# Scores of two pairs in one run, six buffers, and other changes to a two-pass attention kernel

### What is the reference?

```python
def _ln(t, g, b, eps=EPS_LN):
    mu = jnp.mean(t, axis=-1, keepdims=True)
    var = jnp.var(t, axis=-1, keepdims=True)
    return (t - mu) * jax.lax.rsqrt(var + eps) * g + b
...
xs = jnp.transpose(x, (0, 2, 3, 1)).reshape(b, n, c)     # x: (8, 256, 128, 128), n = 16384
qk_in = xs + pos
q = proj(qk_in, Wq, bq)                                  # 8 heads of 32
k = proj(qk_in, Wk, bk)
v = proj(xs, Wv, bv)
k = _ln(k, gK[None, :, None, :], bK[None, :, None, :])
v = _ln(v, gV[None, :, None, :], bV[None, :, None, :])
scores = jnp.einsum('bhnd,bhne->bhde', k, v) / n
out = jnp.einsum('bhnd,bhde->bhne', q, scores)
out = out.transpose(0, 2, 1, 3).reshape(b, n, c)
out = out + out
out = _ln(out, g_ln, b_ln)
...
x = x + _L0_conv_ref(_gn(x), ...)                        # _gn: group norm, 32 groups
```

### Which lines change?

Scores run for two pairs at a time in every second pair, over six instead of four key and value buffers. Tables are loaded per pair into three buffers. VectorE inverts both roots (32 values) and GpSimd multiplies the inverses. Fourteen instead of eighteen groups are normalised before the first pass, three of them instead of eight by VectorE, and three tiles per group instead of two during it. The second half's statistics are aggregated in two steps. Seven groups instead of four are prefetched for the second pass. The ends of both passes are ordered anew.

```diff
-KVR = 4
+KVR = 6
+TABR = 3
-EARLY = 18
-LATE = 2
-DVE_EARLY_AT = {2: 1, 3: 3, 5: 5, 7: 7, 8: 9, 10: 11, 12: 13, 13: 15}
+EARLY = 14
+LATE = 3
+DVE_EARLY_AT = {4: 3, 8: 7, 12: 11}
+FIRST_PART = 28
-NRE = 4
+NRE = 7
...
+            for p in range(PAIRS):
+                if p >= TABR:
+
+                    sp.wait_ge(kv_evac, p - TABR + 1)
+                sp.dma_start(kvtab[p % TABR][:, :, KN:KV], vrow_pair[p].unsqueeze(0).broadcast_to([P, 2, KN])
+                             ).then_inc(tab_loaded[p % TABR], 16)
...
+                    from_part = from_part[:, FIRST_PART * 6 - 3:GROUPS * 6]
                 dve.memset(spacer[:], 0.0)
-                dve.bn_aggr(mv[:, c, :], stats[:, c].rearrange("p g s -> p (g s)")).then_inc(gn_dve, 1)
+                dve.bn_aggr(mv[:, c, :], from_part).then_inc(gn_dve, 1)
+
+            def aggregate_part():
+
+                dve.wait_ge(stats_done, GROUPS + FIRST_PART)
+                dve.memset(spacer[:], 0.0)
+                dve.bn_aggr(mv_part[:], stats[:, 1, 0:FIRST_PART].rearrange("p g s -> p (g s)")).then_inc(part_ready, 1)
...
-            def std_product(p):
+            def inverse(p):
 
                 dve.wait_ge(std_ready, p + 1)
-                dve.tensor_tensor(stdprod[:, p % KVR, :].rearrange("p (t h) -> p t h", t=2), std_of(p, 0), std_of(p, 1),
-                                  ALU.mult).then_inc(prod_ready, 1)
-
-            def inverse(p):
-
-                dve.wait_ge(prod_ready, p + 1)
-                dve.reciprocal(factor[:, p % KVR, :], stdprod[:, p % KVR, :]).then_inc(factor_ready, 1)
+                dve.reciprocal(rstd[:, p % KVR, :], std_places(p)).then_inc(inverse_ready, 1)
...
                 p = PAIRS - 2
                 evacuate(p)
-                std_product(p - 2)
                 inverse(p - 2)
                 sum_squares(p - 1)
-                std_product(p - 1)
-                inverse(p - 1)
-                scale_last_v(p - 1)
                 sum_squares(p)
                 evacuate_tiles(p + 1)
-                std_product(p)
+                inverse(p - 1)
                 inverse(p)
                 sum_tiles(p + 1)
-                scale_last_v(p)
-                std_product(p + 1)
                 inverse(p + 1)
                 scale_last_v(p + 1)
...
             def scale_v(p):
 
+                pool.wait_ge(inverse_ready, p + 1)
+                pool.tensor_tensor(factor_of(p), rstd_of(p, 0), rstd_of(p, 1), ALU.mult).then_inc(factor_ready, 1)
                 pool.wait_ge(factor_ready, p + 1)
...
-                    if t == 0 and p >= 4:
-                        scores(p - 4)
+                    if t == 0 and p >= KVR and p % 2 == 0:
+                        scores(p - KVR)
+                        scores(p - KVR + 1)
+                    if t == 0 and p == PAIRS - 1:
+                        scores(p - KVR + 1)
+                        scores(p - KVR + 2)
...
-            pe.wait_ge(stats_done, 2 * GROUPS - 3)
-            keep_clock(6, 5)
+            pe.wait_ge(stats_done, 2 * GROUPS - 8)
+            keep_clock(14, 5)
             group_norm_sums(1)
-            keep_clock(7, 5)
-
-            pe.wait_ge(lo1_first, 1)
+            keep_clock(3, 5)
+
+            pe.wait_ge(gn_act, 2)
             for j in range(CH):
                 pe.matmul(ps[:, 4 + j, :], zero16[:], zero16[:, 0:1].broadcast_to([P, 512]), start=True, stop=False,
                           skip_group_check=True)
+
+            pe.matmul(ps[:, 5, 0:KV], zero16[:], wkv_hi[:, 0, :], start=False, stop=False, skip_group_check=True)
+            pe.wait_ge(lo1_first, 1)
...
-                if p < PAIRS - 2:
-                    keep_clock(2, (0, 2, 6)[(PAIRS - 3) % KVPS])
+                    keep_clock(5, (0, 2, 6)[(PAIRS - 3) % KVPS])
+                if p == PAIRS - 3:
+                    keep_clock(5, (0, 2, 6)[(PAIRS - 3) % KVPS])
...
             transpose_back(GROUPS - 2)
             keep_clock(4, 1)
-            transpose_back(GROUPS - 1)
+
+            for b in range(2):
+                pe.wait_ge(z_last, b + 1)
+                for t in range(2):
+                    for c in range(CH):
+                        mm = pe.transpose(half_ps[b][:, c, t * W:(t + 1) * W], z[1][:, 2 * b + t, c * P:(c + 1) * P], ident)
+                mm.then_inc(last_turned, 1)
+                if b == 0:
+                    keep_clock(3, 1)
```

More of the change, by code:

```diff
@@ L99, in build @@
         wkv_lo = sb("wkv_lo", [P, CH, KV], F16)
-        kvtab = [sb(f"kvtab{i}", [P, GTILES, 2 * C]) for i in range(2)]
+        kvtab = [sb(f"kvtab{i}", [P, 2, 2 * C]) for i in range(TABR)]
         kadd = sb("kadd", [P, KN])
@@ L128, in build @@
         mv = sb("mv", [P, CH, 2])
+        mv_part = sb("mv_part", [P, 2])
         gmean = sb("gmean", [P, CH])
@@ L162, in build @@
         s_masked = sq[1][:, 0:CH * P].rearrange("p (j d) -> p j d", j=CH)
+        sprime = sq[1][:, CH * P:CH * P + CH * (P + 1)].rearrange("p (j d) -> p j d", j=CH)
         z = [s[:].rearrange("p (t c) -> p t c", t=GTILES) for s in sq[0:2]]
+        m_hi, m_lo = (sq[2][:, i * C:(i + 1) * C].bitcast(F16).rearrange("p (m c) -> p m c", m=2) for i in range(2))
+        otab = sq[2][:, 2 * C:3 * C]
         wout = [flat(t)[:, 0:CH * GPIX].rearrange("p (c t) -> p c t", c=CH) for t in kv[0:2]]
-        first_again = [kvtab[i // 2][:].rearrange("p (h t) c -> p h (t c)", h=2)[:, i % 2, :]
-                       .rearrange("p (c t) -> p c t", c=CH) for i in range(NRE)]
+        first_again = [flat(t).rearrange("p (c t) -> p c t", c=CH)
+                       for t in (kvtab[1], kvtab[2], kvtab[0], kv[4], kv[5], kv[2], kv[3])]
         parts = xr[:].bitcast(F16).rearrange("p c g (s t) -> p c g s t", s=2)
@@ L188, in build @@
         t_ps = [ps[:, 4 + 2 * i:6 + 2 * i, :] for i in range(2)]
+        half_ps = [ps[:, 2 + b, :].rearrange("p (c t) -> p c t", c=CH) for b in range(2)]
         gn_ps = ps[:, 4, 0:2 * CH]
@@ L207, in std_places, with rstd_of, factor_of @@
             return kv[p % KVR][:].rearrange("p t (h d) -> p (t h) d", d=DK)[:, :, NR]
-        def std_of(p, a):
-            return kv[p % KVR][:, :, a * C:(a + 1) * C].rearrange("p t (h d) -> p t h d", d=DK)[:, :, :, NR]
+        def rstd_of(p, a):
+            return rstd[:, p % KVR, :].rearrange("p (t a h) -> p t a h", t=2, a=2)[:, :, a, :]
+        def factor_of(p):
+            return factor[:, p % KVR, :].rearrange("p (t h) -> p t h", t=2)
         def late_tiles(g):
@@ L242, in build @@
         vrow_stored = sem("vrow_stored")
-        tab_loaded = [sem(f"tab_loaded{i}") for i in range(2)]
+        tab_loaded = [sem(f"tab_loaded{i}") for i in range(TABR)]
         reloaded = [sem(f"reloaded{i}") for i in range(NRE)]
@@ L267, in build @@
         stats_done = sem("stats_done")
+        part_ready = sem("part_ready")
+        part_placed = sem("part_placed")
         gn_dve = sem("gn_dve")
@@ L306, in build @@
         z_act = sem("z_act")
-        z_dve = sem("z_dve")
+        last_obn = sem("last_obn")
+        last_var = sem("last_var")
+        last_std = sem("last_std")
+        last_rstd = sem("last_rstd")
+        z_last = sem("z_last")
+        last_turned = sem("last_turned")
         t_ready = sem("t_ready")
@@ L346, in _ @@
             sp.wait_ge(kadd_filled, 1)
[L347 to L352, removed]
+            for p in range(PAIRS):
[3 more added lines that the diff above has]
+                             ).then_inc(tab_loaded[p % TABR], 16)
             def reload(g):
                 if g < NRE:
-                    sp.wait_ge(kv_evac, PAIRS if g >= 2 else PAIRS - 2)
+                    if g < TABR:
+                        sp.wait_ge(kv_evac, PAIRS - TABR + g + 1)
+                    else:
+                        sp.wait_ge(scored, (59, 60, 63, 64)[g - TABR])
                 else:
@@ L379, in _ @@
                 sp.wait_ge(last_ready, c + 1)
[L380 to L383, removed]
+                sp.dma_start(y_group[last - 1][:, c, :], x_again(last - 1)[:, c, :]).then_inc(last_stored, 16)
+            for b in range(2):
+                px = slice(b * GPIX // 2, (b + 1) * GPIX // 2)
+                sp.wait_ge(last_ready, CH + CH * (b + 1))
+                sp.dma_start(y_group[last][:, :, px], x_again(last)[:, :, px]).then_inc(last_stored, 16)
+            sp.wait_ge(stored[0], (GROUPS // 2 - 1) * 16)
             sp.wait_ge(stored[1], (GROUPS // 2 - 1) * 16)
-            sp.wait_ge(last_stored, CH * 16)
+            sp.wait_ge(last_stored, (CH + 2) * 16)
         @block.vector
@@ L401, in group_mean, with place_part @@
                 dve.wait_ge(stats_done, GROUPS * (c + 1))
+                from_part = stats[:, c].rearrange("p g s -> p (g s)")
+                if c == 1:
+                    dve.wait_ge(part_placed, 1)
+                    from_part = from_part[:, FIRST_PART * 6 - 3:GROUPS * 6]
                 dve.memset(spacer[:], 0.0)
```

(108 more changed lines are left out.)

48 lines of the change are left out of this document (21 added, 27 removed).

### Where does the old version spend its time?

How to read it: one execution, slowest core, us unless ns; L and a number is a source line. 1 busy time by engine, 2 the same in 40 slices (tenths; PEclk the granted TensorE clock), 3 DMA queues, 4 the chain that set the end, 5 groups by cost and what they waited for, 6 DMA issues and landing times.

```text
span 413.3 us, 7857 instructions; the slowest of 8 cores (411.3 to 413.3 us)
## 1 busy us (share of the span) xinstructions
PE 349.8 (85%) x2918; PEld 227.0 (55%) x2918; DVE 357.8 (87%) x763; ACT 289.4 (70%) x559; POOL 225.4 (55%) x190
## 2 busy tenths in 40 slices
PE   3311506999999999999999999987999999999982
PEld 3310102455554555545555455546899999999971
DVE  0988998799999999999999999984788888888884
ACT  1043986688777787777877777541399999999992
POOL 1541685366555665556655566520056666666673
PEclk9955765899999999999999999995999999999996
DMA  7999982132323323233232332433369999999944
GB/s 204 318 330 320 328 287 79 32 98 68 100 59 91 82 70 100 56 93 78 71 100 58 92 79 72 100 102 103 103 188 293 288 309 317 274 318 304 306 184 180
DMA packets 39446, 68.54 MB, mean 166 GB/s; under 512 B 2128, under 2 KB 18512, under 8 KB 39408
## 3 DMA queue, kind: packets, MB, share of 16 engines
q1 hardware_dynamic: 39360, 67.91, 54.9%
q0 software_dynamic: 48, 0.13, 0.1%
HBM read 51.13 MB, written 16.90 MB: 165 GB/s over the span
## 4 chain that ended last, share of the span: by engine, by line
PE 51%; ACT 21%; DVE 13%; DMA 7%; issue 5%; SPq 1%; POOL 0%; ACTq 0%; DVEq 0%
PE ps L999 14%; PE ps L1001 12%; PE ps L1000 12%; ACT sq L802 10%; ACT kv L812 10%; PE ps L1025 9%; DMA x_image<-x_dram 7%; DVE stats L397 5%; ACT ostd L799 2%; DVE u L466 2%; DVE orstd L603 1%; SPq L341 1%; PE ps L984 1%; DVE kv L486 1%; PE ps L1112 1%
## 5 line engine op out<-in xcount | busy, mean ns | idle before, releaser
L999 PE MATMUL ps<-wkv_hi,x_image 128*128 128x496 f16 x256 | 96.7, 378 | 4.9 <-POOL x_image L891 4.9
L1000 PE MATMUL ps<-wkv_lo,x_image 128*128 128x496 f16 x256 | 95.8, 374 | 0.0
L1001 PE MATMUL ps<-wkv_hi,x_image 128*128 128x496 f16 x256 | 95.8, 374 | 0.0
L906 POOL TENSOR_TENSOR kv<-kv,factor 128x512 f32<-128x512 f32 x61 | 63.9, 1048 | 46.5 <-DVE factor L521 46.5
L748 ACT ACTIVATE sq<-kv 128x992 f32<-128x992 f32 x63 | 65.0, 1032 | 33.3 <-DVE kv L486 32.9
L486 DVE TENSOR_TENSOR kv<-ps,kvtab 128x992 f32<-128x992 f32 x63 | 74.5, 1183 | 10.3 <-PE ps L1001 9.5
L915 POOL TENSOR_TENSOR x_image<-x_image,kv 128x1024 f32<-128x1024 f32 (+1 forms) x27 | 62.8, 2327 | 27.9 <-ACT kv L812 27.9
L509 DVE TENSOR_REDUCE ssum<-sq 128x32 f32<-128x992 f32 x63 | 71.2, 1130 | 0.0
L1044 PE MATMUL ps<-m_hi,x_image 128*128 128x256 f16 x256 | 70.1, 274 | 0.0
L1045 PE MATMUL ps<-m_lo,x_image 128*128 128x256 f16 x256 | 70.1, 274 | 0.0
L1046 PE MATMUL ps<-m_hi,x_image 128*128 128x256 f16 x256 | 70.1, 274 | 0.0
(11 more groups left out here) (128 smaller groups left out, 475.8 us busy)
## 6 DMA issues: line engine op xcount, KB each, us to landing
x_image<-x_dram SPq DMA_DIRECT2D x60, 512.0 KB, 10.6
kvtab<-vrow_dram SPq DMA_DIRECT2D x32, 496.0 KB, 5.4
y_dram<-x_image SPq DMA_DIRECT2D x27, 512.0 KB, 5.4
kvtab<-x_dram SPq DMA_DIRECT2D x4, 512.0 KB, 5.4
y_dram<-kvtab SPq DMA_DIRECT2D x4, 512.0 KB, 5.0
kv<-wkv_dram SPq DMA_DIRECT2D x1, 512.0 KB, 5.4
y_dram<-x_image SPq DMA_DIRECT2D x2, 256.0 KB, 2.3
cst<-kept_dram SPq DMA_DIRECT2D x1, 393.5 KB, 7.2
```

Source lines behind the costliest of these rows:

```text
L999: pe.matmul(out, hi(c, g)[:, px], wkv_hi[:, c, :], start=c == 0, stop=False)
L1000: pe.matmul(out, hi(c, g)[:, px], wkv_lo[:, c, :], start=False, stop=False)
L1001: return pe.matmul(out, lo(c, g)[:, px], wkv_hi[:, c, :], start=False, stop=c == CH - 1)
```

### How fast was the old version?

| stretch (us) | what | TensorE busy | VectorE | ScalarE | GpSimd | granted clock |
|---|---|---|---|---|---|---|
| 10 to 70 | load, statistics | 16.85 | 55.02 | 33.99 | 33.62 | 0.64 |
| 105 to 200 | first pass | 95.00 | 90.23 | 72.08 | 56.09 | 1.00 |
| 275 to 286 | end of the first pass, mix | 7.35 | 7.32 | 1.90 | 0.00 | 0.71 |
| 300 to 400 | second pass | 99.88 | 88.02 | 92.89 | 67.18 | 1.00 |
| 400 to 413.3 | end | 3.87 | 7.46 | 4.91 | 7.02 | 0.72 |

### What was predicted before the run?

The prediction took TensorE to set the first pass's pace, with VectorE close behind, and ScalarE the second's. Gains of 4.6, about 3, about 2 and about 2.5 us were summed to 12 us, giving 403 us, range 398 to 409.

### Did it help?

New time over old: 0.963, so faster.

The kernel took 399.72 us (median) against 415.27 us beside it: a ratio of 0.963, 95% interval [0.9615, 0.9644], 15.6 us less. The profiled execution took 399.47 us; its slowest core spans 397.7 us.

The account below looks back on a forecast made before the run.

Parts of the forecast that it names:

- joined score runs: First pass, TensorE: joining two runs pays the 0.16 us fixed cost once; 0.08 us a pair over some 58 pairs, 4.6 us.
- VectorE's relief: First pass: dropping the product takes about 0.7 us a pair from VectorE but earns nothing beyond TensorE's pace.
- ScalarE, feared as the new limit: First pass: third late tile fills ScalarE, 76% towards 87% busy; if it shows, 14 us come back, about 422 us.
- Ahead of the first pass: End of load: closer statistics perhaps 1.5 us, aggregation 1.03 us to about 0.2, earlier zero matmuls some 0.7 us; about 3 us.
- Between the passes: Last scores, 2.23 us at the low clock, start earlier as GpSimd scales two of VectorE's three pairs; about 2 us.
- The very end: Kernel end: the 1.95 us transposes run in halves and the last residual goes; about 2.5 us.
- The second pass: Keeps 3.5 us a group on ScalarE; three more prefetched groups ease transfers that do not set the end.

### Why was the prediction right in its main term and wrong in others?

**The main cause: joined score runs, right, and sized too small.** The step was that TensorE sets the pace of the first pass, and that each run of f32 score matmuls between the f16 projections has a fixed cost on it, which a joined run pays once. It is shown: with single runs put back alone, the first pass went from 193.39 us to 201.03 us (by the medians over the cores from 194.22 us to 201.03 us), and the time rose by 7.4 us, nearly half of the 15.6 us. That kernel was timed on another chip, where the first pass started at 71.5 us by the medians instead of 69.1 us, so some of the 7.4 us may be the chip's. The fixed cost was put at 0.16 us, worked out as the gap of a run, 0.71 us, less the span of its weight loads, 0.55 us. A joined run holds TensorE for 1.18 us, so the second pair adds only 0.47 us, less than that span, and the fixed cost is 0.24 us. Over 57 pairs 0.12 us each makes 6.8 us; the pass became 7.07 us shorter on the slowest cores, 6.2 us by the medians, not 4.6 us.

**VectorE's relief earns nothing by itself: right.** With the product and the inverse back on VectorE for all pairs but the last, it was busy 89.90 of 95 us, as full as before, and the time rose by 0.9 us, within the intervals; the first pass took 194.43 us by the medians against 194.22 us. With the relief and single runs nothing of the pass's gain was left. ScalarE, feared as the new limit with a third late tile per group, was not, though it was busy for 79.57 of 95 us: with two tiles per group, and the early groups as before, the pass took 193.93 us.

**Ahead of the first pass: right in kind, 3 us forecast and 4.15 us found.** The steps were that fewer normalisations on VectorE let the last statistics follow the data closer (1.5 us), that their aggregation gets short, and that the zero matmuls come earlier (0.7 us). With the early groups as before the time rose by 3.2 us, and the first pass started 2.3 to 3.1 us later than in the other kernels timed on that chip. The last aggregation started 2.42 us sooner and took 0.28 instead of 1.03 us, and behind it another 0.98 us were gained, though one product of single values there took 1.14 us instead of 0.85 us. A little was given back at the start of the pass: the first four projection matmuls ran at the low clock, 0.41 us each, where before only the first took 0.39 us and the others 0.21 us.

**Between the passes: a gain forecast at 2 us for a reason that holds only in part.** The step was that the last scores start earlier because GpSimd scales two of the three pairs that VectorE scaled. They started 4.96 us behind the last projection instead of 5.59 us, only 0.63 us sooner. The other 2.85 us came behind that start: from there to the second pass it took 5.18 us at a granted clock of 1.00, against 8.03 us at 0.50 before, which is 2.4 against 1.2 GHz. The change also has five filler matmuls, whose results nobody uses, instead of two after the last score runs. With two put back, the clock was low for the last scores on four of the eight cores and high again for the mix, and the stretch took 0.8 us longer on the slowest core; on the other four cores the clock did not fall, and the stretch was 0.3 us shorter. So the fillers account for 0.8 us at most. Before the change TensorE stood idle for 3.13 us ahead of the last scores; in the changed kernel its longest idle time there is 1.27 us. That the shorter idle time under the new order of VectorE and GpSimd kept the clock fits these rows, but with two fillers the idle time was 1.9 to 2.0 us on the cores of either kind, and no run undid the order alone: what kept the clock is not shown.

**The very end: the step that failed.** Halves were to bring 2.5 us, and the sum had no term for the stores: transfers, it said, do not set the end. The computation did end 3.2 us sooner, 7.37 us instead of 10.56 us behind the scaling of the last group but one, but 2.85 us were given back in the stores (2.35 us by the medians over the cores), and 0.34 us stayed. Those 3.2 us are of several edits at once, which no run separates: the halves, VectorE's scaling of two tiles, which took 2.98 us and held up the transposes, now on ScalarE, and a granted clock of 1.00 instead of 0.81. Three groups' stores now meet at the end. ScalarE does the second half of the gain and bias of the last group but two (group 29) only at 387.49, between the halves of the last group, so GpSimd's residual for it ends at 390.68; SyncE, which issues in order, holds the last but one group's stores behind that of group 29 until 391.13, though the first of those outputs was ready about 1.8 us earlier, and the DMA engines moved nothing from 388.90 to 391.40. Without that one store the end came 2.9 us sooner, and the last stores in whole rows of 2 KB instead of 1 KB changed nothing: it is that store, not the row size. How much of the 2.9 us is its place in the order and how much the 512 KB that it moves, no run separates.

**The second pass: no change forecast, 0.56 us found.** Seven prefetched groups did not speed up a pass that ScalarE and TensorE pace at about 3.5 us a group. Its first six matmuls started 0.21 us apart before, at the low clock, and 0.13 us apart after, some 0.5 us together; whether that is the 0.56 us was not tested.

The time of 399.7 us lies inside the forecast range, but the sum of 12 us came near the 15.6 us only because the gains sized too small outweighed the one that was taken back. The 3.48 us between the passes, moreover, came for the most part from a clock that the forecast did not count on.

### What carries over to other kernels?

Where short matmuls of another type cut into a stream of long ones, read the cost of the switch from the start of the last long matmul to the next one, for a single and, if a trace has it, a double run: the span of the loads inside the run, 0.55 us here where the second pair added 0.47 us, understates what joining saves. When an end is shortened on the computing engines, look at what the in-order store queue then holds: work that is put off to fill a gap can put its store ahead of the ones that are ready first.

### What did the runs show of the hardware?

VectorE's product of two SBUF operands of 16 values took 173 ns at the least and 1141 ns at the most in the first pass before the change (105 to 200 us), by when GpSimd was busy (timelines of the kernel before):

```profile
140.25 1.15 POOL L895 TENSOR_TENSOR x_image<-u,x_image 128x512 f16<-128x512 f32 x1 [0.86 <-ACT x_image L741]
140.53 0.92 DVE L515 TENSOR_TENSOR stdprod<-kv 128x16 f32<-128x16 f32 x1
```

```profile
195.52 0.18 DVE L515 TENSOR_TENSOR stdprod<-kv 128x16 f32<-128x16 f32 x1
```

At 140.53 it took 0.92 us and ended as GpSimd's subtraction, 140.25 to 141.40, did; at 195.52, with GpSimd idle from 194.60 to 196.06, it took 0.18 us. The reciprocal with one input took 252 to 255 ns throughout. The Trainium skill, "SBUF — State Buffer", section "SBUF: two separate sides", says that a VectorE instruction with two SBUF inputs and a GpSimd one that reads SBUF share a port pair under an exclusive lock, and that the loser is blocked for the whole instruction; by that rule the trace agrees, 1141 ns being about the length of GpSimd's 1160 ns instruction. These waits, of up to 1 us a pair, cost the pass little: TensorE set its pace, and with the product back on VectorE the pass took 194.43 us against 194.22 us by the medians over the cores.
